# Constant products on TensorE at the head, ScalarE's casts reordered around the transposed rows, guesses of later batches moved

### What does this kernel compute?

```python
# for each of 4 batches; N = 256 tokens
Q, K = ctx @ Wq.T, ctx @ Wk.T                # 64 wide, 4 heads
sim = sum over heads of Q K^T / (4 * 4)      # = ctx (Wq^T Wk) ctx^T scaled
threshold = 76th largest of each row of sim
A = sigmoid(sim) * (sim >= threshold);  A = (A + A^T) / 2
x = x + (1 - g) * layernorm(x) + g * A       # g = sigmoid(gamma_raw)
xn = layernorm(x)
combine = top-2 softmax weights of xn @ gate_w, times alpha
y_e = gelu(xn @ fc1_w[e] + b1[e]) @ fc2_w[e] + b2[e]      # e = 0..7
x = x + sum_e combine[:, e] * y_e
```

### Which lines change?

Four things. (1) Two constant products follow m and four follow the first u on TensorE. (2) GpSimd casts the high part of expert 2 (`POOL_HI` is 3), and ScalarE's high cast and its negative become two calls, `weight_hi` and `weight_neg`. ScalarE's order in the head becomes: negative of 2, both casts of 3, copies of the scores, gate part, both casts of 4, then the transposed rows, then the high cast of 5; the rest of 5, 6 and 7 and the cast of b2 go into steps 0 to 3. (3) GpSimd issues the accumulating loads of 2 and 3 around the gate's second part, of 4 after the second layer norm's power, and of 5, 6, 7 in steps 0, 1, 2. (4) For batches 2 and 3 the spread is taken at expert 4 (was 5), the first guess at 5 (was 7), signs at 6 (was 7), the middle guess and signs again at 7 (were 0 of the next batch), and the better guess and counts at 0 (was 1); the dropping of eight is at 1 (was 2), and top2 and combine stay at expert 2, behind it.

```diff
--- before.py
+++ after.py
@@ -27,7 +27,7 @@
 REPLACED = -3.0e38
 ROUNDS = 2
 DAMPINGS = (0.8, 0.5)
-POOL_HI = 2
+POOL_HI = 3
 WARM_FIRST = 9
 WARM_BEFORE_XN = 18
 B2_AFTER = 4
@@ -360,8 +360,10 @@
                 keep_warm(WARM_FIRST)
                 pe.wait_ge(attn_in, 16)
                 nc.tensor.matmul(p_g[0:D, 0:D], wq_sb, wk_sb, start=True, stop=True).then_inc(m_ready, 1)
+                keep_warm(2)
                 pe.wait_ge(m_copied, 1)
                 u_of(0)
+                keep_warm(4)
                 sim_of(0)
                 pe.wait_ge(ctx_in, 16)
                 for b in range(1, BATCHES):
@@ -436,7 +438,7 @@
 
                 b, e = divmod(s, EXPERTS)
                 if b == 0:
-                    if e < POOL_HI:
+                    if e < 2:
                         pe.wait_ge(w_lo_ready[e][0], 1)
                     else:
                         pe.wait_ge(w_rest_in[e], 16)
@@ -459,7 +461,7 @@
             def down(s):
 
                 b, e = divmod(s, EXPERTS)
-                if b == 0 and e < POOL_HI:
+                if b == 0 and e < 2:
                     pe.wait_ge(w_lo_ready[e][1], 1)
                 pe.wait_ge(h_hi_ready, s + 1)
                 if s >= 2:
@@ -555,7 +557,12 @@
             def weight_hi(e):
                 act.wait_ge(w_in[e], 16)
                 nc.scalar.activation(w_hi[:, e], w_sb[:, e], ACT.Copy).then_inc(w_hi_ready, 1)
-                act.wait_ge(w_hi_ready, e - POOL_HI + 1)
+
+            def weight_neg(e):
+                if e < POOL_HI:
+                    act.wait_ge(w_hi_early, e + 1)
+                else:
+                    act.wait_ge(w_hi_ready, e - POOL_HI + 1)
                 nc.scalar.activation(w_lo[:, e], w_hi[:, e], ACT.Copy, scale=-1.0).then_inc(w_neg_ready, 1)
 
             def xt_hi_of(b):
@@ -606,19 +613,19 @@
             for b in range(1, BATCHES):
                 u_copy(b)
             sigmoid(0)
-            weight_hi(POOL_HI)
+            weight_neg(2)
+            weight_hi(3)
+            weight_neg(3)
             for b in range(1, BATCHES):
                 sim_copy(b)
             nc.scalar.activation(gate_parts[:, :, 0], gate_sb, ACT.Copy).then_inc(gate_hi_ready, 1)
-            weight_hi(POOL_HI + 1)
             spread_of(1)
-            act.wait_ge(b2_in, 16)
-            nc.scalar.activation(b2_hi[:], b2_sb[:], ACT.Copy).then_inc(b2_hi_ready, 1)
-            weight_hi(POOL_HI + 2)
-            weight_hi(POOL_HI + 3)
+            weight_hi(4)
+            weight_neg(4)
             signs_of(1)
             xt_hi_of(0)
             signs_again_of(1)
+            weight_hi(5)
             for s in range(STEPS):
                 b, e = divmod(s, EXPERTS)
                 more = b + 1 < BATCHES
@@ -629,23 +636,28 @@
                     act.wait_ge(logits_t_ready, b + 1)
                     nc.scalar.activation(logits_t[:], LOGITS_T, ACT.Copy).then_inc(logits_t_copied, 1)
                 hidden_hi(s)
-                if e == 0 and more and b:
-                    signs_again_of(b + 1)
                 if e == (2 if b else 1):
 
                     act.wait_ge(gap_ready, b + 1)
                     nc.scalar.activation(gap_th[:], gap[:], ACT.Tanh, scale=0.5).then_inc(gap_th_ready, 1)
-                if POOL_HI + 4 + s < EXPERTS:
-                    weight_hi(POOL_HI + 4 + s)
+                if s < 3:
+                    weight_neg(5 + s)
+                if s < 2:
+                    weight_hi(6 + s)
+                if s == 3:
+                    act.wait_ge(b2_in, 16)
+                    nc.scalar.activation(b2_hi[:], b2_sb[:], ACT.Copy).then_inc(b2_hi_ready, 1)
                 if e == 2 and more:
                     sigmoid(b + 1)
                     base(b + 1)
                 if e == 5:
                     comb_hi_of(b)
-                if e == 5 and b + 2 < BATCHES:
+                if e == 4 and b + 2 < BATCHES:
                     spread_of(b + 2)
+                if e == 6 and b + 2 < BATCHES:
+                    signs_of(b + 2)
                 if e == 7 and b + 2 < BATCHES:
-                    signs_of(b + 2)
+                    signs_again_of(b + 2)
 
         @block.gpsimd
         def _(pool):
@@ -659,7 +671,7 @@
                 nc.gpsimd.tensor_copy(w_hi[:, e], w_sb[:, e]).then_inc(w_hi_early, 1)
 
             def weight_rest(e):
-                pool.wait_ge(w_neg_ready, e - POOL_HI + 1)
+                pool.wait_ge(w_neg_ready, e - 1)
                 nc.gpsimd.dma_start(w_lo[:, e], w[:, e].bitcast(F32R), accum_op=ALU.add).then_inc(w_rest_in[e], 16)
 
             def weight_lo(e, j):
@@ -697,20 +709,20 @@
             rstd(veps1, rstd1, 0, ln1_veps, ln1_rstd)
             weight_lo(0, 0)
             weight_hi(1)
+            weight_hi(2)
             base(0)
             weight_lo(1, 0)
+            weight_rest(2)
             pool.wait_ge(gate_hi_ready, 1)
             nc.gpsimd.tensor_tensor(gate_parts[:, :, 1], gate_sb, gate_parts[:, :, 0], ALU.subtract).then_inc(
                 gate_lo_ready, 1)
-            weight_rest(2)
+            weight_rest(3)
             pool.wait_ge(masked, TILES)
             weight_lo(0, 1)
-            weight_rest(3)
             rstd(veps2, rstd2, 0, ln2_veps, ln2_rstd)
             weight_rest(4)
             pool.wait_ge(xn_ready, TILES)
             weight_lo(1, 1)
-            weight_rest(5)
             for s in range(STEPS):
                 b, e = divmod(s, EXPERTS)
                 more = b + 1 < BATCHES
@@ -718,9 +730,8 @@
                     hidden_lo(s)
                 if s == 0:
                     rstd(veps1, rstd1, 1, ln1_veps, ln1_rstd)
-                    weight_rest(6)
-                if s == 1:
-                    weight_rest(7)
+                if s < 3:
+                    weight_rest(5 + s)
                 if more and b and e == 0:
                     rstd(veps1, rstd1, b + 1, ln1_veps, ln1_rstd)
                 if more and e == 3:
@@ -1102,27 +1113,24 @@
                 b, e = divmod(s, EXPERTS)
                 nxt = b + 1
                 more = nxt < BATCHES
-                if more and b and e == 0:
-                    for t in range(TILES):
-                        middle_guess(nxt, t)
-                if more and e == (1 if b else 0):
+                if more and e == 0:
                     for t in range(TILES):
                         better_guess(nxt, t)
                     for t in range(TILES):
                         count_above(nxt, t)
                     flag_few(nxt)
                     drop_above(nxt)
-                if b < BATCHES and e == (2 if b else 0):
-                    top2(b)
+                if s == 0:
+                    top2(0)
                 if more and e == 1:
                     take_eight(0)
                 if s == 1:
                     combine(0)
+                if more and e == 1:
                     drop_eight(0)
-                if b and b < BATCHES and e == 2:
+                if 0 < b < BATCHES and e == 2:
+                    top2(b)
                     combine(b)
-                if more and b and e == 2:
-                    drop_eight(0)
                 if more and e == 2:
                     know_missed(nxt)
                     ln1_affine(nxt)
@@ -1135,14 +1143,18 @@
                     b2_parts_of()
                 if more and e == 5:
                     residual(nxt)
+                if e == 5 and nxt + 1 < BATCHES:
+                    guesses(nxt + 1)
                 if more and e == 6:
                     normalise(nxt)
                 if b < BATCHES and e == 6:
                     comb_parts_of(b)
+                if e == 7 and nxt + 1 < BATCHES:
+                    for t in range(TILES):
+                        middle_guess(nxt + 1, t)
                 if more and e == 7:
                     xt_lo_of(nxt)
-                if e == EXPERTS - 1 and nxt + 1 < BATCHES:
-                    guesses(nxt + 1)
+                if e == 7 and nxt + 1 < BATCHES:
                     ln1(nxt + 1)
                 if b < BATCHES and e == B2_AFTER + LAG + 1:
                     add_biases(b)
```

### What did one profiled run look like?

The page is one execution under the profiler, slowest core; times in us unless marked ns, Lnnn a source line. Parts: engine busy times, 40 slices in busy tenths (PEclk is TensorE's granted clock), DMA queues, the critical chain, the costliest instruction groups (busy, mean ns, idle before and its releaser), DMA issues.

```text
span 133.9 us, 2763 instructions
## 1 busy us (share of the span) xinstructions
PE 120.3 (90%) x904; PEld 110.1 (82%) x904; DVE 96.1 (72%) x399; ACT 89.5 (67%) x213; POOL 64.4 (48%) x65
## 2 busy tenths in 40 slices
PE   6796985289999999999699999996999999999990
PEld 3443753279998999999599999995999999999990
DVE  0068897193799489999987699999787436933472
ACT  3188999959999849866388498645954644446510
POOL 2047658715763974543059535330793335453300
PEclk9999999968999999999999999999999999999999
DMA  2999948995396000002000000020000002000002
GB/s 64 250 389 417 410 164 133 198 197 105 47 149 120 5 0 0 2 5 78 0 2 0 2 5 2 0 78 2 5 0 0 5 0 78 0 0 5 2 0 78
DMA packets 3380, 10.05 MB, mean 75 GB/s; under 512 B 396, under 2 KB 868, under 8 KB 3364
## 3 DMA queue, kind: packets, MB, share of 16 engines
q1 hardware_dynamic: 2500, 6.71, 13.8%
q0 software_dynamic: 864, 3.15, 13.6%
HBM read 8.81 MB, written 1.05 MB: 74 GB/s over the span
## 4 chain that ended last, share of the span: by engine, by line
PE 56%; DVE 21%; ACT 16%; issue 4%; DVEq 0%; ACTq 0%
PE p_y L477 23%; PE p_h L455 22%; DVE acc L1052 5%; ACT w_hi L557 4%; ACT w_lo L559 3%; DVE left L871 3%; ACT h_act L574 2%; DVE above L833 2%; PE p_y L355 2%; PE p_g L339 1%; ACT h_hi L582 1%; DVE picked L1009 1%; PE p_y L339 1%; DVE left L882 1%; PE p_g L403 1%
## 5 line engine op out<-in xcount | busy, mean ns | idle before, releaser
L688 POOL TENSOR_TENSOR h_lo<-h_act,h_hi 128x512 fp32r<-128x512 f32 x31 | 40.5, 1309 | 48.1 <-ACT h_hi L582 33.3
L574 ACT ACTIVATE h_act<-p_h,small_sb 128x256 f32<-128x256 f32 x64 | 26.7, 469 | 19.3 <-PE p_h L455 18.4
L455 PE MATMUL p_h<-xt_hi,w_hi 128*128 128x256 f32 x128 | 33.7, 286 | 2.9 <-ACT xt_hi L566 2.7
L455 PE MATMUL p_h<-xt_hi,w_lo 128*128 128x256 f32 x128 | 33.3, 282 | 0.0
L1052 DVE SCALAR_TENSOR_TENSOR acc<-p_y,comb,acc 128x256 f32<-128x256 f32 x55 | 24.0, 476 | 11.0 <-PE p_y L477 10.2
L477 PE MATMUL p_y<-w_hi,h_hi 128*128 128x256 f32 x126 | 26.1, 288 | 2.5 <-DVE acc L1052 2.5
L455 PEld LDWEIGHTS p_h<-xt_hi,w_hi 128*128 128x128 f32 x128 | 24.6, 193 | 3.4 <-issue 3.3
L455 PE MATMUL p_h<-xt_lo,w_hi 128*128 128x256 f32 x128 | 26.0, 284 | 0.0
L477 PE MATMUL p_y<-w_hi,h_lo 128*128 128x256 f32 x126 | 25.0, 280 | 0.0
L477 PE MATMUL p_y<-w_lo,h_hi 128*128 128x256 f32 x126 | 25.0, 280 | 0.0
L455 PEld LDWEIGHTS p_h<-xt_hi,w_lo 128*128 128x128 f32 x128 | 24.7, 193 | 0.0
(11 more groups left out here) (141 smaller groups left out, 184.6 us busy)
## 6 DMA issues: line engine op xcount, KB each, us to landing
w_sb<-w SPq DMA_DIRECT2D x8, 512.0 KB, 7.9
w_lo<-w POOLq DMA_DIRECT2D x6, 512.0 KB, 5.7
x_sb<-x SPq DMA_DIRECT2D x1, 768.0 KB, 8.2
out<-acc SPq DMA_DIRECT2D x3, 256.0 KB, 2.5
x_sb<-x SPq DMA_DIRECT2D x1, 256.0 KB, 4.1
out<-acc SPq DMA_DIRECT2D x2, 128.0 KB, 2.0
attn_sb<-attn SPq DMA_DIRECT2D x1, 192.0 KB, 4.7
small_sb<-small SPq DMA_DIRECT2D x1, 97.5 KB, 4.3
```

Source lines behind the costliest of these rows:

```text
L455: last = nc.tensor.matmul(dst, w_[:, e, 0, k, c * P:(c + 1) * P], v[:, b % 2, k, :], start=n == 0, stop=n == len(trio) - 1)
L574: last = nc.scalar.activation(h_act[:, s % 2, c], tiled(p_h[s % 2])[:, c, :], ACT.Gelu, bias=b1_sb[:, e, c:c + 1])
L688: nc.gpsimd.tensor_tensor(h_lo[:, s % (LAG + 1)], h_act[:, s % 2], h_hi[:, s % (LAG + 1)], ALU.subtract).then_inc(h_lo_ready, 1)
```

### What were the times without the change?

| | |
|---|---|
| median of 3 runs | 135.93 us |
| the profiled execution | 135.68 us, span 133.9 us |
| TensorE busy | 120.3 us (90%), 904 products |
| VectorE, ScalarE, GpSimd busy | 96.1, 89.5, 64.4 us |
| chain that ended last | PE 56%, DVE 21%, ACT 16%, issue 4% |
| first up product starts | 27.25 us |

### What did the forecast say?

TensorE was taken to bound the kernel: its start at 27.25 us, its work and its later waits. Gains 1.8 + 1.0 + 2.0 + 0.2 - 0.6 = 4.4 us gave 131.5 us, range 129.5 to 133.7.

### Did it help?

Run time went down by 3.5%.

The changed kernel takes 131.01 us (130.71 to 131.09, four runs) against 135.8 us for the kernel before in the same session: ratio 0.9647, 95% interval 0.9618 to 0.9677, or 4.8 us less. The span of the profiled execution went from 133.9 to 129.2 us. TensorE is busy for 120.0 us (120.3 before). The six constant products added 1.5 us to that and the end of the slow stretch took about 1.7 us from it, so the rest of the gain is idle time.

What follows compares the result with a forecast made beforehand.

Steps and rivals of the forecast that it cites:

- The start: Before the first up product: four casts taken out ahead of the transposed rows' cast win 1.8 of 2.75 us idle.
- the 0.8 us: In the head: transposes come 0.8 us later, as GpSimd's power follows two long instructions behind a later gate part.
- The path that was feared: In the head: gate part copied about 1 us later by ScalarE, delaying GpSimd's power and the transposes by 0.8 us.
- The clock: After the idle stretch: low granted clock loses 1.7 us; a shorter gap wins back 1.0 us.
- The late weights: Experts 5 to 7: weights cast later while TensorE asks sooner, costing 0.6 us of waits.
- The later waits: Batches 1 and 2: accumulation waits of 1.2 us on VectorE; moving guesses and counts earlier wins 2.0 of 2.5 us.
- The constant products: In the head: they fill waits of 0.3 and 0.5 us for m and u, running a little over; 0.2 us won.

### Why was the prediction right, and which of its steps were not?

The time was forecast at 131.5 us and came out at 131.01, but as a sum of errors that offset each other: the earlier start and the clock won more than was said, the constant products and a wait in batch 0 cost more.

**The main cause.** ScalarE's casts of weights stood ahead of the cast of batch 0's transposed rows, and TensorE waited 2.75 us for that cast and then ran its first products at half clock. With the regrouping of the casts alone the kernel took 132.46 us instead of 135.67, 3.2 of the 4.8 us, and the first up product started at 24.41 us instead of 27.25. With the guesses of batches 2 and 3 moved alone it took 133.61 us instead of 135.79, the other 2.2 us. The six constant products cost half a microsecond of it.

**The start.** The claim was that the casts hold up the start, and that only 1.8 us of the 2.75 would be won, because GpSimd's power for the second layer norm, and so the transposes, would come 0.8 us later. The casts were right, the size was not: the start came 2.40 us earlier, and 2.98 us (24.27) with the constant products taken out. The step that failed is the 0.8 us. It was put down to two long instructions that stand in GpSimd's queue between the gate part and the power. They stood there in the kernel before too, together with a third, the issue of the first accumulating load, which the change had moved ahead of the gate part, into an idle stretch at 17.45 us. The gate part did come 1.15 us later (19.69 against 18.54), yet the power started at 22.41 us, when VectorE had its input ready, after 0.32 us in which GpSimd was idle. From there it was even faster: the normalisation started 0.83 us after that input was ready (23.17 us after 22.34), against 1.20 us before (22.95 after 21.75). The transposes began at 23.73 us against 23.51, and the 0.22 us are what is left of the 0.58 that the constant products had pushed the head back. The path that was feared exists, with a margin of a third of a microsecond: with the high cast of expert 2 put back on ScalarE the gate part came 1.1 us later still, the transposes began at 24.48 us, the first up product at 25.70 us, and the time was 131.89.

**The clock.** 1.0 of the 1.7 us that the dip cost was counted. All of it came: the granted clock reads 1.00 from 24 to 42 us, and the fifth expert's up product, up(4), gained a further 1.69 us on the start. That the idle stretch was the cause is shown by filling it with 23 more constant products and leaving everything else: the clock stayed at 1.00 with the start still at 27.26 us, and the kernel took 134.80 us instead of 135.79, so that of 1.45 us won by up(4) 1.0 reached the end. In the kernel before the granted clock of 0.60 (27.3 to 30 us) and 0.68 (30 to 32 us) is a mean of two levels, 1.2 and 2.4 GHz: within the dip products of 256 columns start 0.21 us apart, outside it 0.11 to 0.12. The Trainium skill says the same in TensorE: Matmul & The Clock Gate, Part 1: the gate takes one of two settings, and a value between them is inferred, not a third one. The trace agrees: the window from 28 to 30 us, inside the dip, reads 0.50.

**The late weights.** 0.6 us was set down for experts 5 to 7 being ready too late. That step named the wrong thing: 1.43 us were given back between up(4) and up(5), and the trace has no wait of TensorE for a weight. ScalarE had no gap between 24.3 and 39 us; what was moved behind the transposed rows stood ahead of the gelus of steps 2 and 3, and TensorE waited 0.97 us for a gelu. It had waited 0.44 us for an accumulation just before; that was hidden, as the gelu ended at 39.06 us all the same. With a 1.08 us operation on ScalarE (the affine step of batch 1) moved behind that gelu up(5) started 0.98 us earlier. So a part of the work moved out of the head is paid for later, since ScalarE is as full there. That run took 130.79 us, 0.2 us less than the changed kernel, with ranges that overlap (0.33 us in the traces), as TensorE then reached the normalised rows of batch 1 before GpSimd's power was done.

**The later waits.** 2.0 us was forecast and 2.0 was measured: 1.04 in batch 1, 0.96 in batch 2, the wait falling from 1.24 us to 0.28 and 0.27. The reason given, VectorE's queue order, held: with the guesses moved alone both waits fell to 0.28 and 0.26 us, and with the casts regrouped alone both stayed at 1.25.

**The constant products.** 0.2 us won was forecast; they cost 0.5 to 0.6 us. Put behind m and the first u, they filled waits of 0.3 and 0.5 us with products that ran for 0.24 to 0.27 us each at that point, six of them 1.50 us (0.54 and 0.96 us in the chain). The first score started at 6.16 us instead of 5.57 and took the same 1.22 us. With them taken out the kernel took 130.49 us. It was said that they run a little over the waits, which speaks for a loss; the gain of 0.2 us had no working behind it.

**The sum.** Forecast: 1.8 + 1.0 + 2.0 + 0.2 - 0.6 = 4.4. Measured on TensorE: 2.40 (with the products' loss in it) + 1.69 + 2.00 - 1.43 = 4.66. The clock, the later waits and the casts as the cause were foreseen; that the total is so near is partly luck, as the misses of the start without the products (+1.2 us) and of the clock (+0.7) met those of the products (-0.8) and of the wait in batch 0 (-0.8).

### What carries over to other kernels?

When a cast or copy that the busiest engine waits for stands in a queue behind work that is needed later, moving that work behind it pays twice if the idle stretch also drew TensorE's clock down; but look at what the queue holds behind the point, because if that engine is full there too, a part comes back as a new wait within a few steps. Work out the length of filler products at the pace that they run at where they are put (0.24 to 0.27 us here at the head, 0.115 us behind the transposes) against the wait that they fill: on a chain of dependent operations every part that sticks out is lost. And after one wait is removed, ask which wait stands next: 0.97 us taken away was worth 0.2 to 0.3 us here.

### What did the runs show of the hardware that was not expected?

- The same instructions with the same idle stretch of 2.75 us drew the clock down for different lengths. In the kernel before, the window from 27.3 to 30 us read 0.60 and the first up products still started 0.11 us apart; with only the guesses moved, which changes nothing before that point, they started 0.21 us apart from 27.61 us on and the windows read 0.50:

```profile
27.30:30.00 2.70, 2.70 (x13) 2.63 (x14) 2.60 (x14) 1.07 (x5) 0.00 (x0) 0.50 1.05 193
30.00:32.00 2.00, 2.00 (x11) 1.79 (x10) 0.76 (x4) 1.79 (x5) 0.00 (x0) 0.50 0.96 184
```

  TensorE's pace differed before the dip already: the same 18 constant products ahead of the transposes took 3.18 us in one trace and 4.05 us in the other.

```profile
18.91 3.18 PE L355 MATMUL p_y<-warm 128*128 128x256 bf16 x18
18.90 4.05 PE L355 MATMUL p_y<-warm 128*128 128x256 bf16 x18
```

  The length of a dip read from one trace can thus be too low or too high. The time followed it only a little: of the fourteen executions of the kernel before that were timed beside the six experiments, the five with a mean granted clock of 0.975 took 135.67 to 135.88 us and the nine others (0.985 or 0.987) 135.14 to 135.82 us. The Trainium skill, in TensorE: Matmul & The Clock Gate, Part 1, says that the point at which the array goes over to full speed varies by half a microsecond from run to run. These two traces agree that it varies, but by more: by the spacing of the products their slow stretch ends near 31.3 us in one and near 33.3 us in the other.
- The clock column reads 1.00 in the whole head, yet nine constant products took 2.10 us there, 0.23 each, and 26 of the same took 3.00 us, 0.115 each, later. In the head the pace of the products, half of the later one, tells the level (1.2 GHz), not the column.
- GpSimd's power on 128 x 2 elements reads 1.07 us in the kernel before and 0.71 us in the changed one, at the same place in the computation. In the three traces whose GpSimd issues an accumulating load right ahead of it (the kernel before, the one with the idle stretch filled, the one with only the guesses moved) it reads 1.07 to 1.08 us, and its record starts 0.3 us before that issue ends; in the four in which GpSimd was idle right ahead of it it reads 0.71 to 0.72. With the high cast of expert 2 back on ScalarE, where it stands directly behind the remainder of a weight, it reads 1.01. So the extra time is most likely a wait for what stands ahead of it in the queue. No run moved the issue alone.
